# Attention weights packed per partition, with bias sums taken from the folded products, in a two-layer cross-attention kernel

## The edit

The transposed Wq and Wk lie side by side in one array, with the key bias as one more column, and Wv and Wo in another; both are stored so that a partition's part is contiguous, and are loaded in two or four pieces. The "vo" arrays of "a" and "v" are issued on ScalarE's queue. No row is spread by DMA any more: TensorE spreads the key rows with a matmul, and the other rows enter one partition ahead of the sum over partitions. The sums for the biases of the normalisation are taken from the folded products: `take_M` reads each block of the product three times (sum for u, low part, part of m), and `add_key_rows` reads Wv Wo. `spread_u` puts u on a diagonal ahead of the sum over partitions. The order of the lists changes accordingly. The diff, cut to its core:

```diff
+        def load_weights(engine, w, n, k, which):
+            target = {"qk": raw_qk, "vo": raw_vo}[w][n % 2]
+            for j, (first, end) in enumerate(pieces(w, k)):
+                if j in which:
+                    engine.dma_start(target[:, first:end, :],
+                                     weights[k][w][:, first:end, :]).then_inc(s[f"{w}_slot{n % 2}_{j}_loaded"], 16)
...
-            load_weights(0, "a", ("WkT",), "qk_weights_a")
-            for j, sem_name in enumerate(("qk_weights_a", "Wq1_loaded", "Wq2_loaded", "Wq3_loaded")):
-                part = slice(j * P, (j + 1) * P)
-                sp.dma_start(raw[0]["WqT"][:, :, part],
-                             weights["a"]["WqT"].rearrange("(c p) n -> p c n", p=P)[:, :, part]).then_inc(s[sem_name], 16)
+            load_weights(sp, "qk", 0, "a", (0,))
+            sp.dma_start(key_row[:, :, :], key_rows).then_inc(s["key_row_loaded"], 16)
             sp.dma_start(cols[:, :], vectors).then_inc(s["columns_loaded"], 16)
-            load_rows("a")
-            load_weights(0, "a", ("WvT", "Wo"), "vo_weights_a")
+            load_weights(sp, "qk", 0, "a", (1, 2, 3))
+            load_weights(sp, "qk", 1, "v", (0, 1))
             load_batch(0)
-            load_weights(1, "v", ("WkT", "WqT"), "qk_weights_v")
-            load_rows("v")
-            load_weights(1, "v", ("WvT", "Wo"), "vo_weights_v")
-            load_gain("a")
-            load_gain("v")
-            for target, name in ((bias_attn, "a_bo"), (row["v_bo"], "v_bo"), (bias_1, "1_bo"), (bias_fc, "fc_b")):
-                spread_row(target, name, "biases_loaded")
+            for name, at, count in ROWS:
+                sp.dma_start(bias_rows[at:at + count, :], rows[name]).then_inc(s["bias_rows_loaded"], 16)
             sp.wait_ge(s["G_done"], 1)
-            sp.wait_ge(s["u_step"], NE)
-            sp.wait_ge(s["m_step"], SUM_STEPS)
-            load_weights(2, "1", ("WqT", "WkT"), "qk_weights_1")
+            sp.wait_ge(s["m_raw_step"], RAW_STEPS)
+            load_weights(sp, "qk", 2, "1", (0, 1))
             sp.wait_ge(s["H_done"], 1)
-            sp.wait_ge(s["row_step"], ROW_STEPS[0])
-            load_weights(2, "1", ("WvT", "Wo"), "vo_weights_1")
+            sp.wait_ge(s["row_scaled"], NE)
+            load_weights(sp, "vo", 2, "1", (0, 1))
             sp.dma_start(raw_fc[:, :, :], fc_W.rearrange("(c p) n -> p c n", p=P)).then_inc(s["fc_loaded"], 16)
...
+            def fold_M(n, k):
+                for first, end in pieces("qk", k):
+                    loaded(pe, "qk", k, range(first, end))
+                    for j in range(ND):
+                        mm = fold(G_bank[n][j][:, 0:KEY_WIDTH], lambda e: WqT(n, e)[:, j * P:(j + 1) * P],
+                                  lambda e: WkT(n, e, KEY_WIDTH), range(first, end))
+                mm.then_inc(s["G_done"], 1)
...
+                loaded(pe, "vo", k, chunks)
+                mm = fold(H_bank[n][j][:, :], lambda e: WvT(n, e)[:, j * P:(j + 1) * P], lambda e: Wo(n, e), chunks)
...
+            def spread_key_row():
+                pe.wait_ge(s["key_row_loaded"], 16)
+                for j, bank in enumerate((N0, N1)):
+                    pe.matmul(bank[:, 0:KEY_WIDTH], ones[0:1, :], key_row[0:1, j, :],
+                              start=True, stop=True).then_inc(s["b2_spread"], 1)
+            def fold_u(n):
+                pe.wait_ge(s["u_step"], n + 1 if n < 2 else 2 + NE)
                 pe.matmul(u_bank[n][:, :], ones[:, :], u_part[:, :], start=True, stop=True).then_inc(s["u_done"], 1)
...
-            fold_M(0, "a", 0)
-            fold_M(0, "a", 1)
-            fold_O(0, "a", 0)
-            fold_O(0, "a", 1)
+            spread_key_row()
+            fold_M(0, "a")
+            fold_O(0, "a", 0, (0, 1))
+            fold_O(0, "a", 1, (0, 1))
+            fold_O(0, "a", 0, (2, 3))
+            fold_O(0, "a", 1, (2, 3))
             pe.wait_ge(s["M_split"], 1)
-            fold_M(1, "v", 0)
-            fold_M(1, "v", 1)
-            fold_u(0, "a")
-            fold_m(0, "a")
+            pe.wait_ge(s["m_step"], SUM_STEPS)
+            fold_M(1, "v")
+            pe.wait_ge(s["b2_ready"], 2)
             turn_x(0)
             pe.wait_ge(s["O_split"], 1)
+            pe.wait_ge(s["row_step"], ROW_KEYS[0][-1])
             fold_O(1, "v", 0)
             fold_O(1, "v", 1)
             turn_keys(0)
+            pe.wait_ge(s["M_split"], 2)
+            fold_m(0, "a")
+            fold_m(1, "v")
+            fold_u(0)
...
                 if "W" in stages:
-                    pe.wait_ge(s["u_copied"], 1)
-                    pe.wait_ge(s["m_copied"], 1)
-                    fold_m(1, "v")
+                    fold_u(1)
+                    pe.wait_ge(s["m_copied"], 2)
...
                     pe.wait_ge(s["O_split"], 2)
-                    fold_row(1, "v")
-                    fold_M(2, "1", 0)
-                    pe.wait_ge(s["m_copied"], 2)
-                    fold_u(1, "v")
-                    fold_M(2, "1", 1)
+                    fold_row("v")
+                    pe.wait_ge(s["u_copied"], 2)
+                    fold_M_half(2, "1", 0)
+                    pe.wait_ge(s["row_copied"], 1)
...
+            load_weights(act, "vo", 0, "a", (0, 1))
+            load_weights(act, "vo", 1, "v", (0, 1))
             act.wait_ge(s["ones_ready"], 1)
             act.activation(row_sum["1"][:, 0:1], ones[:, 0:1], ACT.Exp)
+            take_key_row()
             act.wait_ge(s["columns_loaded"], 16)
+            scale_rows(0, "a", (0, 1))
             high_M(0, "a")
-            act.wait_ge(s["vo_weights_a"], 32)
-            act.wait_ge(s["vb_ready"], 1)
-            scale_rows(0, "a", range(NE))
+            scale_rows(0, "a", (2, 3))
             high_O(0, "a")
+            scale_rows(1, "v", (0, 1))
             high_M(1, "v")
             high_x(0)
-            act.wait_ge(s["vo_weights_v"], 32)
-            act.wait_ge(s["vb_ready"], 2)
-            scale_rows(1, "v", range(NE))
+            scale_rows(1, "v", (2, 3))
             high_O(1, "v")
             high_keys(0)
...
+            def take_M(n, k):
+                dve.wait_ge(s["b2_ready"], n + 1)
+                dve.wait_ge(s["m_raw_step"], RAW_STEPS * (n + 1))
+                if n > 0:
+                    dve.wait_ge(s["u_column_ready"], n)
+                for j in range(ND):
+                    dve.wait_ge(s["M_high"], ND * n + j + 1)
+                    u_last = dve.tensor_tensor_reduce(u_terms[:, j, :], G_bank[n][j][:, 0:KEY_WIDTH], b2[k][:, :], 1.0, 0.0,
+                                                      ALU.mult, ALU.add, u_column[k][:, j:j + 1])
+                    split = dve.scalar_tensor_tensor(out=M[k][:, LO, j, :], in0=G_of(n, j), scalar=column(k + "_g1", j),
+                                                     in1=M[k][:, HI, j, :], op0=ALU.mult, op1=ALU.subtract)
+                    if j > 0:
+                        dve.wait_ge(s["m_step"], SUM_STEPS * n + j)
+                    dve.scalar_tensor_tensor(out=m_part[k][:, :], in0=G_of(n, j), scalar=column(k + "_b1", j),
+                                             in1=m_part[k][:, :] if j > 0 else m_raw[:, 0:C],
+                                             op0=ALU.mult, op1=ALU.add).then_inc(s["m_step"], 1)
+                u_last.then_inc(s["u_column_ready"], 1)
+                split.then_inc(s["M_split"], 1)
...
+            def add_key_rows(n, k):
+                dve.wait_ge(s["O_high"], n + 1)
+                for j in range(NC):
+                    step = ROW_KEYS[n][j]
+                    dve.wait_ge(s["row_step"], step - 1)
+                    dve.scalar_tensor_tensor(out=row_part[:, :], in0=H_bank[n][j][:, :], scalar=column(k + "_b2", j),
+                                             in1=row_part[:, :], op0=ALU.mult, op1=ALU.add).then_inc(s["row_step"], 1)
...
-            bias_keys_and_queries(0, "a")
-            bias_values(0, "a")
-            sum_u(0, "a")
-            split_M(0, "a")
+            dve.wait_ge(s["columns_loaded"], 16)
+            take_M(0, "a")
+            multiply_biases(0, "a")
+            add_key_rows(0, "a")
+            split_O(0, "a")
             take_moments_of_keys(0)
             take_moments_of_queries(0)
             finish_moments(0)
-            split_O(0, "a")
-            bias_keys_and_queries(1, "v")
-            bias_values(1, "v")
-            copy_u(0, "a")
-            copy_m(0, "a")
-            split_M(1, "v")
+            take_M(1, "v")
             low_x(0)
-            dve.wait_ge(s["biases_loaded"], 64)
-            dve.tensor_tensor(bias_attn[:, :], bias_attn[:, :], row["v_bo"][:, :], ALU.add).then_inc(s["row_added"], 1)
+            multiply_biases(1, "v")
+            add_key_rows(1, "v")
+            add_bias_row("v", "attn")
             split_O(1, "v")
             low_keys(0)
             n, a = 1, 0
             fold_v_was_read(dve)
+            copy_m(0, "a")
+            copy_m(1, "v")
```

(180 more changed lines are left out.)

136 lines of the change are left out of this document (60 added, 76 removed).

## What the kernel has to compute

```python
def _cma(x1, x2, ln1_g, ln1_b, ln2_g, ln2_b, Wq, bq, Wk, bk, Wv, bv, Wo, bo):
    x1n, x2n = _ln(x1, ln1_g, ln1_b), _ln(x2, ln2_g, ln2_b)
    q, k, v = x1n @ Wq + bq, x2n @ Wk + bk, x2n @ Wv + bv
    attn = softmax(einsum('bqe,bke->bqk', q, k) * scale)
    return einsum('bqk,bke->bqe', attn, v) @ Wo + bo
# layer 0: x is 256x512, keys 256x256 a batch, 4 batches a core
output = _cma(x, ctx, ...a) + _cma(x, fside, ...v) + x
x = _ln(output, ln_g, ln_b) @ fc_W + fc_b + output
# layer 1
x = x + softmax((x @ Wq + bq) @ (ctx @ Wk + bk).T * scale) @ (ctx @ Wv + bv) @ Wo + bo
```

## The kernel as it stood

| what | value |
|---|---|
| time, median of 3 runs (lowest to highest) | 233.54 us (233.18 to 248.76) |
| profiled execution, span of the slowest core (core 3) | 240.8 us |
| spans of cores 0 to 3, mean granted TensorE clock | 239.0 to 240.8 us, 0.849 to 0.859 |
| spans of cores 4 to 7, mean granted TensorE clock | 226.5 to 228.4 us, 0.961 to 0.985 |
| busy on core 3: TensorE, VectorE, ScalarE, GpSimd | 225.2, 170.1, 90.9, 117.7 us |
| DMA on core 3 | 16640 packets, 21.47 MB |
| share of the chain that ended last: TensorE, DMA | 76%, 9% |

### Its profile

One profiled execution on the slowest core, in us unless ns is written; L12 is line 12 of the kernel. 1 busy time (PEld: TensorE's weight loads), 2 busy tenths in 40 slices (PEclk: granted clock), 3 DMA queues, 4 the chain that ended last, 5 costly groups with the idle time before them and its releaser, 6 DMA issues.

```text
span 240.8 us, 3425 instructions; the slowest of 8 cores (226.5 to 240.8 us)
## 1 busy us (share of the span) xinstructions
PE 225.2 (94%) x1184; PEld 187.5 (78%) x1184; DVE 170.1 (71%) x419; ACT 90.9 (38%) x202; POOL 117.7 (49%) x131
## 2 busy tenths in 40 slices
PE   6957995999999999999999999999999999997994
PEld 6743583459876577898998999899899989876962
DVE  0076975477999978968787867858783677574663
ACT  2021404236534551264541545453146344343340
POOL 1006779651599990338933427760460920563400
PEclk9997987588888888888888888888888899999999
DMA  6999989989350020020050020220000121000013
GB/s 154 205 290 326 184 138 141 216 235 377 142 174 0 0 87 1 3 87 3 0 162 12 3 87 0 91 62 25 0 3 1 44 90 44 0 4 0 0 44 131
DMA packets 16640, 21.47 MB, mean 89 GB/s; under 512 B 1008, under 2 KB 10480, under 8 KB 16624
## 3 DMA queue, kind: packets, MB, share of 16 engines
q1 hardware_dynamic: 16624, 21.27, 32.5%
HBM read 19.17 MB, written 2.10 MB: 88 GB/s over the span
## 4 chain that ended last, share of the span: by engine, by line
PE 76%; DMA 9%; SPq 8%; DVE 3%; ACT 1%; issue 1%; DVEq 0%; POOL 0%
PE bank L337 44%; PE bank L414 11%; DMA t_Wo<-Wo_v 9%; PE bank L386 9%; PE bank L358 9%; SPq L247 2%; SPq L251 2%; PE bank L443 1%; PE bank L458 1%; SPq L288 1%; SPq L290 1%; SPq L265 1%; SPq L269 1%; ACT t_probs L711 1%; DVE t_exp_bias L915 1%
## 5 line engine op out<-in xcount | busy, mean ns | idle before, releaser
L414 PE MATMUL bank<-t_Wo,t_WvT 128*128 128x512 f32 x48 | 28.5, 749 | 7.8 <-DMA t_Wo<-Wo_a 4.5
L414 PEld LDWEIGHTS bank<-t_Wo,t_WvT 128*128 128x128 f32 x48 | 11.0, 239 | 21.3 <-issue 16.5
L414 PE MATMUL bank<-t_WkT,t_WqT 128*128 128x256 f32 x96 | 25.8, 434 | 1.2 <-DMA t_WqT<-WqT_a 1.2
L414 PEld LDWEIGHTS bank<-t_WkT,t_WqT 128*128 128x128 f32 x96 | 21.1, 221 | 6.6 <-DMA t_WqT<-WqT_a 1.5
L337 PE MATMUL bank<-t_Wfc,t_oT 128*128 128x512 f32 x96 | 25.0, 417 | 1.2 <-ACT t_oT L677 1.2
L337 PEld LDWEIGHTS bank<-t_Wfc,t_oT 128*128 128x128 f32 x96 | 19.1, 203 | 5.5 <-ACT t_oT L677 1.8
L1314 POOL TENSOR_TENSOR t_y<-t_y,t_bias 128x512 f32<-128x512 f32 x6 | 7.5, 1279 | 18.1 <-DVE t_shift L933 18.1
L1288 POOL TENSOR_TENSOR t_rows_a<-t_a_hat,t_rows_a 128x512 fp32r<-128x512 f32 x4 | 5.2, 1293 | 22.4 <-ACT t_rows_a L705 22.4
L1341 POOL TENSOR_TENSOR t_row_part<-t_row_part,t_row_term 128x512 f32<-128x512 f32 x10 | 13.4, 1342 | 4.2 <-ACT t_row_term L730 3.5
L337 PE MATMUL bank<-t_xT,t_M_a 128*128 128x256 f32 x96 | 14.3, 312 | 0.0
L386 PE MATMUL bank<-t_Wvo_a,t_cT_a 128*128 128x512 f32 x48 | 14.0, 433 | 0.0
(11 more groups left out here) (219 smaller groups left out, 540.0 us busy)
## 6 DMA issues: line engine op xcount, KB each, us to landing
t_ctx_in<-ctx SPq DMA_DIRECT2D x8, 256.0 KB, 3.7
t_x_in<-x SPq DMA_DIRECT2D x4, 512.0 KB, 3.8
out<-t_y SPq DMA_DIRECT2D x6, 256.0 KB, 2.0
t_WqT<-WqT_a SPq DMA_DIRECT2D x4, 256.0 KB, 7.3
t_Wo<-Wo_a SPq DMA_DIRECT2D x1, 1024.0 KB, 13.0
t_fside_in<-fside SPq DMA_DIRECT2D x4, 256.0 KB, 6.7
t_WqT<-WqT_v SPq DMA_DIRECT2D x1, 1024.0 KB, 13.3
t_Wo<-Wo_v SPq DMA_DIRECT2D x1, 1024.0 KB, 22.3
```

What stands on the lines that cost most here:

```text
L414: mm = pe.matmul(out, left(e), right(e), start=e == 0, stop=e == NE - 1)
```

## Timing with the edit

The kernel now needs 7.8% more time.

The changed kernel is slower. Over the runs that can be compared, its time is 1.0776 times that of the kernel before (95% interval 1.067 to 1.0881): 251.3 to 251.4 us against 233.2 to 233.5. The medians, 255.22 and 235.02 us, also hold executions in which the cores of one die ran at a lower clock; they are left out of the ratio. The profiled execution took 251.38 us, with spans of 245.5 to 249.6 us on the eight cores.

A forecast was written before the change was run, and what follows sets the result against it. At its start the kernel was taken as bound by TensorE waiting for weights, then by TensorE's own work. 4 + 6 - 3.3, and 1 for the clock, gave about 7.5 us more: likeliest 241 us, range 233.5 to 248.

The forecast's parts named there:

- The end of the first product: TensorE's folds at the start: they could begin some 5 us sooner, so the product ends at 13.5 us instead of 18.4.
- The chain from that end to the first projection: Bias sums in one chain across VectorE and GpSimd: 41 us, so the first projection starts near 54.5 us, 4 later.
- The wait for the second u: TensorE behind the first projection: about 6 us, as GpSimd places u only after splitting both sets of context rows.
- A give-back of 3.3 us: The 3.3 us wait for the row sum, no longer ahead of TensorE, gives back half of the second u's wait.
- The lowered clock: TensorE after the gaps: a lowered clock adds 1 us.
- nothing behind the second projection absorbed any of it: Later part of the kernel: nothing there can absorb the about 7.5 us more, since TensorE is busy.

## Afterwards

### Why the direction was right and the size wrong

The changed kernel took 1.0776 times as long as the one before, about 18 us more; 7.5 us had been forecast (241 us, at most 248). The main cause of the loss is that the bias sums became one serial chain, across VectorE and GpSimd, which starts at the end of the first product Wq Wk' and goes on behind the first projection, and that the change at the same time made that product end later by putting the value and output weights on a second queue. By parts, on core 5: 7.4 us late product, 6.1 us longer chain, 8.8 us between the first and the second projection, of a span that grew by 22.8 (by 20.1 to 21.0 on the other three cores of its die). Undone singly on the chip, each part gave its time back: with the value and output weights issued behind the others on SyncE's queue the kernel took 242.9 us at best instead of 251.3, with the second u placed earlier 242.3, with the second m summed earlier 245.2, and with all three 229.9, under the 233.2 of the kernel before.

- **The end of the first product was put at 13.5 us; it was 25.9.** This is the term that failed, and it alone is 12.4 us. The forecast counted what the new layout saves and put down nothing for the second queue. But the DMA engines serve both queues: from 5 to 10 us ScalarE's queue moved 194 packets and 1.08 MB, SyncE's 161 packets and 0.15 MB, so the weights needed second took 85% of the engines' time in that stretch and the weights needed first landed after 15.7 us. With everything in order on one queue they landed after 6.5 us and the product ended at 13.4 us on one core, and at 13.2 to 17.4 over all eight: but for the queue the estimate would have held on most cores. The Trainium skill says as much in "DMA: Bandwidth & Descriptors", section "Issuing engines are not separate DMA queues": loads started by different engines run on the same 16 DMA engines and interleave. The trace agrees: the two queues' shares of 84.9% and 10.7% add up to 95.6% of the same engines' time. Some 2 us of the 12.4 are TensorE's own pace, an estimate: behind the late weights the granted clock was 0.50, the 1.2 GHz level, from 18 to 24 us, and the last 16 matmuls took 5.50 us, where half of the 32 of the second product (7.10 us) is 3.55.
- **The chain from that end to the first projection was put at 41 us; it was 38.3.** The mechanism and nearly the size were right: three readings of each product block, the additions on GpSimd, the moments and the normalising, the second m sum and the second readings follow one another. Two terms were off, to opposite sides: GpSimd normalised the batch in 5.4 us (42.83 to 48.24) where 8 had been put down, and took 6.4 for the second m sum (48.22 to 54.57) where 5 had. Why it normalised faster is not shown: loads filled 0.92 and 0.84 of the DMA engines' time from 42 to 46 us and stopped then, and VectorE, busy nearly all of that work before the change, was idle from 44 to 48 us. That TensorE's own work would not hide the chain was right too: it waited 6.56 us for the normalised batch and 3.39 us for the low part of x.
- **The wait for the second u was put at 6 us; it was 5.89.** The mechanism was right: GpSimd idled 11.14 us and split both sets of rows before it placed u, whose column had been there for 15 us. With the call moved ahead the wait vanished and 8 to 9 us of time with it.
- **A give-back of 3.3 us was counted and did not come.** The forecast took the wait for an output row, 3.3 us before, as gone. It was 2.86 us after the change: from 96.62 us TensorE waited 1.5 us for GpSimd's additions, which ended at 98.16, and the rest for one bias row that VectorE adds late in its list (98.74 to 99.42).
- **The lowered clock was put at 1 us and was more.** Behind the gaps the granted clock was 0.50 of full speed, the 1.2 GHz level, from 64 to 66 us, and again from 75 to 77:

```profile
64.00:66.00 2.00, 2.00 (x7) 1.36 (x6) 2.00 (x5) 0.00 (x0) 0.00 (x0) 0.50 0.01 4
...
75.00:77.00 2.00, 1.66 (x3) 0.84 (x3) 0.00 (x0) 0.00 (x0) 0.29 (x1) 0.50 0.00 0
```

  (Stretch in us, its length, busy time of TensorE, its weight loads, VectorE, ScalarE and GpSimd with instructions, granted clock, DMA share, GB/s; changed kernel.) The first projection took 5.26 us against 2.98 before, the second 4.41 against 3.00, and the matmul between them 2.07 against 1.10: 4.7 us in all. With all three edits the projections took 3.31 and 3.02 us. Beside the 9.3 us of the two gaps (3.39 and 5.89), that is half as much again.
- **The sum again, with what was measured.** The first projection came 13.5 us later instead of 4, the second 8.8 further behind it instead of 6 plus a part of the clock, and nothing was given back: 22.3 of the 22.8 us that the span of core 5 grew by. On this core nothing behind the second projection absorbed any of it, as forecast; on cores 4 and 7 of the same die 2.8 and 6.3 us were absorbed there.

What the change does bring was hidden under this. With the three moves of calls the kernel is 0.9767 times the one before (0.9656 to 0.9877). On core 5 the first product then ends at 13.3 us instead of 18.4, but core 5 was the latest of the cores before and the earliest now: over the cores it is 13.3 to 17.3 against 14.0 to 18.4. The second projection starts no earlier (50.8 to 55.7 us, against 48.3 to 54.8 on cores 4 to 7 before); the gain lies behind it, where the first turn of probabilities follows after 23.7 to 24.2 us instead of 25.6 to 30.8. That the packed loads make the kernel faster is not shown. Whether the remaining 6.2 us wait for the normalised batch can also be taken away was not tried.

### What to carry to other kernels

Here the DMA engines were 95% busy from 5 to 10 us with one issuing queue and 96% with two: the second changed who got them. What the critical engine needs first should not share the DMA engines with what it needs second; here the queue with the larger packets got most of the bytes. Where sums are moved behind a product to save loads, follow the whole chain from the product's end through every engine's list, in order, and look for the engine that idles while its next work is already possible; here two calls moved ahead in GpSimd's list were worth 12 to 15 us by their own runs. And count a gap of TensorE with the lowered clock behind it, not by its length alone. Compare more than one core and execution: with the loads in the same order, core 2 ended its first product at 13.36 us in one execution and at 17.24 in another.

### What the runs showed of the hardware

- With two queues busy, the DMA engines served nearly as many packets of one as of the other: 191 and 193 from 10 to 15 us, with 1.02 and 0.43 MB (194 and 161 from 5 to 10 us). The bytes went by the size of the packets. The Trainium skill's page "DMA: Bandwidth & Descriptors", section "Queues, rings and completion order", says that an engine goes round its queues a packet at a time. The nearly equal counts are in line with it, as far as what the profile counts as a packet is what the page means, which no run here shows.
- The pace of TensorE at the start differed from core to core in the same execution, and not the landing of the weights. With all three edits the first weights landed after 6.0 us (median of four pieces) on core 5 and 6.2 on core 2, but the same 32 matmuls of the first product took 7.56 us (5.73 to 13.29) and 10.12 us:

```profile
5.12 2.08 PE L449 MATMUL bank<-t_key_row,t_ones 1*128 1x257 f32 x4
7.12 10.12 PE L419 MATMUL bank<-t_raw_qk 128*128 128x257 f32 x32
```

  (Core 2; the first line took 1.13 us on core 5.) The product ended at 17.24 us there, and the spans were 228.0 and 221.2 us. Cores 1 and 6 look like core 2, and these three are the slowest of the eight, so they set the time of that execution. The record has the granted clock at 1.00 on both cores up to 18 us; what makes the difference is not shown.
